# Softmax in five attention layers: subtraction of the maximum as a tensor pass, one exponential per unit, sums by VectorE

## The diff under test

The exponential no longer subtracts the maximum and no longer sums: one activation covers the four heads of a unit. A new pass over the whole unit subtracts the maxima: on VectorE straight out of PSUM where there are no position scores (layers 1, 3 and 4), on GpSimd in place where there are (layers 0 and 2, `lower`). VectorE sums the exponentials by a reduction, and no longer scales the maxima. With position scores VectorE's sums come two units behind its maxima, instead of one. The PSUM buffer of the scores is released by the subtraction and no more by the exponential (layers 1, 3 and 4). In layer 0 GpSimd no longer adds the mask for each unit: the position phase adds it to its constants (`mask`), from which VectorE stages the rows.

In the diff below `S_LAG` is 2 with position scores and 1 without, `BEFORE` is 2 in layer 0 and 0 elsewhere, `AHEAD` is 2, and `heads_first` is 3 in layers 0, 2, 3 and 4 and 2 in layer 1.

```diff
@@ -306,12 +306,14 @@
         late += [(w1, w["w1"]), (b1, w["b1"]), (w2, w["w2"])]
         late += [(rows[:, i, :], w[n]) for i, n in enumerate(("g1", "be1", "b2", "g2", "be2"))]
     if segments:
-        loads += [(seg_w, w["seg_w"]), (seg_c, w["seg_c"]), (seg_m8, w["seg_m"]), (neg_m, w["neg_m"])]
+        loads += [(seg_w, w["seg_w"]), (seg_c, w["seg_c"]), (seg_m8, w["seg_m"])]
     CONSTS = 3
     heads_first = HEAD_NARROW if not big else HEAD_POST if post else HEAD
     x_turn = X_TURN if pre else X_TURN_RAW
     k_turn = KEYS_TURN_POST if post else KEYS_TURN
     UNITS = UN + LAG + 2
+    S_LAG = 2 if pos is not None else 1
+    BEFORE = AHEAD if segments else 0
 
     with nc.Block() as block:
 
@@ -423,10 +425,15 @@
                 pool.wait_ge(seg_used.sem, seg_used.at(t, i))
                 nc.gpsimd.tensor_tensor(seg_t[:], over(seg_m[:], 1, G), over(seg_d[:, b, hs], 2, S2), ALU.mult
                                         ).then_inc(seg_inner.sem, 1)
-                pool.wait_ge(seg_inner.sem, seg_inner.at(t, 2 * i + 1))
-                nc.gpsimd.tensor_tensor(seg_t[:], seg_t[:], over(neg_m[:], 1, G), ALU.add).then_inc(seg_inner.sem, 1)
-                pool.wait_ge(seg_inner.sem, seg_inner.at(t, 2 * i + 2))
+                pool.wait_ge(seg_inner.sem, seg_inner.at(t, i + 1))
                 nc.gpsimd.tensor_tensor(pv, pv, seg_t[:], ALU.add).then_inc(seg_used.sem, 1)
+
+            def lower(t, i):
+
+                s = i % NB
+                sv = sc[:, s, :].rearrange("p (h k) -> p h k", h=G)
+                pool.wait_ge(found.sem, found.at(t, i + 1))
+                nc.gpsimd.tensor_tensor(sv, sv, over(mx[:, s, :], 2, keys), ALU.subtract).then_inc(lowered.sem, 1)
 
             def finish(t, i):
 
@@ -436,13 +443,18 @@
                     power(t, 18, stat[:, 1, :], stat[:, 2, :])
 
             def start(t):
-                for i in range(heads_first + AHEAD if segments else 0):
-                    add_segments(t, i)
+                for i in range(heads_first + BEFORE):
+                    if segments:
+                        add_segments(t, i)
+                    if pos is not None and i >= BEFORE:
+                        lower(t, i - BEFORE)
 
             def turn(t, first=False, last=False):
                 for i in range(UN):
                     if segments and i >= heads_first and i + AHEAD < UN:
                         add_segments(t, i + AHEAD)
+                    if pos is not None and heads_first <= i + S_LAG < UN:
+                        lower(t, i + S_LAG)
                     pool.wait_ge(summed.sem, summed.at(t, i + 1))
                     pool.wait_ge(p_turned.sem, p_turned.at(t, i + 1 - NB))
                     nc.gpsimd.tensor_tensor(pr[:, i % NB, :].rearrange("p (h k) -> p h k", h=G),
@@ -542,14 +554,9 @@
 
             def exponential(t, i):
 
-                act.wait_ge(maxed.sem, maxed.at(t, i + 1))
+                act.wait_ge(lowered.sem, lowered.at(t, i + 1))
                 act.wait_ge(probs.sem, probs.at(t, i + 1 - NB))
-                for c in range(G):
-                    hs = slice(c * keys, (c + 1) * keys)
-                    ins = nc.scalar.activation(ex[:, i % NB, hs], psS[i % 2][:, hs] if pos is None else sc[:, i % NB, hs],
-                                               ACT.Exp, bias=mx[:, i % NB, c:c + 1], scale=scale,
-                                               accum_out=sm[:, i % NB, c:c + 1])
-                ins.then_inc(exped.sem, 1)
+                nc.scalar.activation(ex[:, i % NB, :], sc[:, i % NB, :], ACT.Exp, scale=scale).then_inc(exped.sem, 1)
 
             def copy_probs(t, i):
                 act.wait_ge(p_turned.sem, p_turned.at(t, i + 1))
@@ -876,8 +881,8 @@
 
                 for i in range(heads_first):
                     soft(t, i)
-                    if i >= 1:
-                        sums(t, i - 1)
+                    if i >= S_LAG:
+                        sums(t, i - S_LAG)
 
             def project(t):
                 if big:
@@ -908,24 +913,27 @@
                 src = psS[i % 2][:, 0:GK].rearrange("p (h k) -> p h k", h=G)
                 dve.wait_ge(scored.sem, scored.at(t, i + 1))
                 dve.wait_ge(exped.sem, exped.at(t, i + 1 - NB))
+                sv = sc[:, s, :].rearrange("p (h k) -> p h k", h=G)
                 if pos is not None:
                     if segments:
                         dve.wait_ge(seg_used.sem, seg_used.at(t, i + 1))
                     else:
                         dve.wait_ge(pos_in[b % 2].sem, pos_in[b % 2].at(t, 16 * (b // 2 + 1)))
-                    sv = sc[:, s, :].rearrange("p (h k) -> p h k", h=G)
                     v.tensor_tensor(sv, src, p_sb[:, b % 2, G * g * WIN:G * (g + 1) * WIN].rearrange(
                         "p (h k) -> p h k", h=G)[:, :, 0:S2], ALU.add).then_inc(added.sem, 1)
                     dve.wait_ge(added.sem, added.at(t, i + 1))
                     src = sv
                 v.reduce_max(mx[:, s, :], src, AX_X).then_inc(found.sem, 1)
-                dve.wait_ge(found.sem, found.at(t, i + 1))
-                v.tensor_scalar(mx[:, s, :], mx[:, s, :], -scale, None, ALU.mult).then_inc(maxed.sem, 1)
+                if pos is None:
+                    dve.wait_ge(found.sem, found.at(t, i + 1))
+                    v.tensor_tensor(sv, src, over(mx[:, s, :], 2, keys), ALU.subtract).then_inc(lowered.sem, 1)
 
             def sums(t, i):
                 s = i % NB
                 dve.wait_ge(exped.sem, exped.at(t, i + 1))
                 dve.wait_ge(probs.sem, probs.at(t, i + 1 - NB))
+                v.reduce_sum(sm[:, s, :], ex[:, s, :].rearrange("p (h k) -> p h k", h=G), AX_X).then_inc(totalled.sem, 1)
+                dve.wait_ge(totalled.sem, totalled.at(t, i + 1))
                 v.reciprocal(rc[:, s, :], sm[:, s, :]).then_inc(summed.sem, 1)
 
             def finish(t, i):
@@ -986,12 +994,12 @@
                     step.end()
 
             def turn(t, first=False, last=False):
-                for i in range(heads_first - 1 if big else 0):
+                for i in range(heads_first - S_LAG if big else 0):
                     sums(t, i)
-                for i in range(heads_first, UN + 1):
+                for i in range(heads_first, UN + S_LAG):
                     if i < UN:
                         soft(t, i)
-                    sums(t, i - 1)
+                    sums(t, i - S_LAG)
                     if i == heads_first and not first:
                         residual(t - 1)
                     if post and not first:
@@ -1088,11 +1101,35 @@
         def _(pool):
             make_identity(nc, pool, ident, zeroed, made)
             nc.gpsimd.memset(ones[:], 1.0).then_inc(made, 1)
+            if neg:
+                pool.wait_ge(neg_in, 32)
+                nc.gpsimd.tensor_scalar(neg_m[0:R2], neg_m[0:R2], neg, 0.0, ALU.mult, ALU.add).then_inc(neg_made, 1)
+                pool.wait_ge(neg_made, 1)
+                pool.wait_ge(cst_copied, H)
+
+                def mask(t, s):
+                    nc.gpsimd.tensor_tensor(cst_m[0:R2, s % 2, :, :], cst[0:R2, :, bass.ds(first_at - 2 * s - t * 2 * AT_ONCE, WIN)],
+                                            over(neg_m[0:R2, bass.ds(t * AT_ONCE + s, 1), :].rearrange("p o j -> p (o j)"), 1, H),
+                                            ALU.add).then_inc(masked.sem, 1)
+
+                for s in range(AT_ONCE):
+                    if s >= 2:
+                        pool.wait_ge(staged.sem, staged.at(0, s - 1))
+                    mask(0, s)
+                with pool.Fori(1, turns) as t:
+                    for s in range(AT_ONCE):
+                        pool.wait_ge(staged.sem, staged.at(t, 0) + s - 1)
+                        pool.sem_inc(apart_c, 1)
+                        mask(t, s)
 
         @block.sync
         def _(sp):
             for t, src in loads:
                 sp.dma_start(t, src).then_inc(w_in, 16)
+            if neg:
+                for i in range(2):
+                    sp.dma_start(neg_m[batches * i:batches * (i + 1)].rearrange("p a j -> p (a j)"),
+                                 w["mask"][i:i + 1, :].broadcast_to([batches, pairs * WIN])).then_inc(neg_in, 16)
             if seg_out:
                 sp.wait_ge(seg_copied, 1)
                 sp.dma_start(seg_out[0], segs[:, 0, :]).then_inc(seg_stored, 16)
@@ -1186,10 +1223,13 @@
                     dve.wait_ge(multiplied.sem, multiplied.at(t, s + 1))
                     dve.wait_ge(stored[s].sem, stored[s].at(t, 0))
                     dve.sem_inc(apart_v, 1)
+                    if neg:
+                        dve.wait_ge(masked.sem, masked.at(t, s + 1))
                     for c, (a, b) in enumerate(SPLIT):
                         ins = v.tensor_tensor(
                             stage[0:R2, s, a:b, :], ps[s % 2][c][0:R2, 0:(b - a) * WIN].rearrange("p (n j) -> p n j", n=b - a),
```

(33 more changed lines are left out.)

## The program it belongs to

```python
# layer 0
ac = jnp.einsum('bqnd,bcnd->bnqc', q + content_bias, k)
bd = _rel_shift(jnp.einsum('bqnd,brnd->bnqr', q + position_bias, r), k.shape[1])
ef = jnp.einsum('bqnd,snd->bnqs', q + segment_bias, segment_encoding)
ef = jnp.where(segment_matrix[:, None], ef[..., 1:], ef[..., :1])
scores = (ac + bd + ef) / jnp.sqrt(jnp.float32(D))
scores = scores - NEG * content_mask
probs = jax.nn.softmax(scores, axis=-1)
attn = jnp.einsum('bnqc,bcnd->bqnd', probs, v)
# layer 2
attn = jax.nn.softmax((content + pos_shift) * scale, axis=-1)
# layers 1, 3 and 4: softmax of the scores (scaled in 3 and 4), no position scores
```

## The kernel as it stood

| phase | from to, us | length | PE busy | DVE busy | ACT busy | POOL busy | granted clock |
|---|---|---|---|---|---|---|---|
| pos0 | 0 to 227 | 227 | 185.95 | 124.01 | 27.47 | 0.86 | 0.97 |
| att0 | 227 to 1510 | 1283 | 1085.17 | 680.32 | 821.09 | 826.15 | 0.93 |
| att1 | 1510 to 2442 | 932 | 871.39 | 345.92 | 716.77 | 210.94 | 0.99 |
| pos2 | 2442 to 2646 | 204 | 168.06 | 114.34 | 23.59 | 0.65 | 0.96 |
| att2 | 2646 to 3698 | 1052 | 815.73 | 592.26 | 672.52 | 405.02 | 0.78 |
| att3 | 3698 to 4423 | 725 | 616.27 | 431.95 | 568.11 | 539.09 | 0.96 |
| att4 | 4423 to 5104 | 681 | 557.70 | 399.63 | 526.70 | 387.81 | 0.92 |
| moe | 5104 to 6042 | 938 | 922.28 | 335.03 | 400.94 | 16.96 | 0.99 |

### Its profile

How to read it: one execution, slowest core, us unless ns; L and a number is a source line. 1 busy time by engine, 2 the same in 40 slices (tenths; PEclk the granted TensorE clock), 3 DMA queues, 4 the chain that set the end, 5 groups by cost and what they waited for, 6 DMA issues and landing times. The chain is left out here.

```text
span 6042.5 us, 121907 instructions
## 1 busy us (share of the span) xinstructions
PE 5222.6 (86%) x33010; PEld 3505.6 (58%) x33010; DVE 3023.5 (50%) x7605; ACT 3757.2 (62%) x14586; POOL 2387.5 (40%) x2617
## 2 busy tenths in 40 slices
PE   8788888887899999877787776888878887999999
PEld 4465666665566666445555553444445555777777
DVE  5455555554333333555565564656556555333333
ACT  1366666665687787236666665888867886444444
POOL 0366666665222222023443443777755554000000
PEclk9999999998999999997777777999989998999999
DMA  5511111110100000561111110000000001000000
GB/s 178 178 46 47 43 47 47 45 44 28 30 19 17 14 19 14 171 187 51 54 58 51 54 55 15 19 17 19 16 27 22 25 22 50 7 10 9 9 10 7
DMA packets 245875, 269.07 MB, mean 45 GB/s; under 512 B 46336, under 2 KB 210368, under 8 KB 245440
## 3 DMA queue, kind: packets, MB, share of 16 engines
q1 hardware_dynamic: 225216, 258.78, 14.1%
q10 hardware_dynamic: 20480, 8.40, 0.5%
HBM read 160.15 MB, written 106.97 MB: 44 GB/s over the span
## 5 line engine op out<-in xcount | busy, mean ns | idle before, releaser
L448 POOL TENSOR_TENSOR att_pr<-att_ex,att_rc 128x308 f32<-128x308 f32 (+1 forms) x1280 | 1077.7, 842 | 1859.5 <-DVE att_rc L929 1847.5
L711 PE MATMUL att_psS<-att_k_bd,att_qT 128*128 128x154 f32 (+2 forms) x3584 | 1064.4, 406 | 215.1 <-ACT att_ex L549 146.2
L549 ACT ACTIVATE att_ex<-att_psS,att_mx 128x77 f32<-128x77 f32 (+1 forms) x3072 | 1013.3, 365 | 296.6 <-DVE att_mx L923 295.6
L549 ACT ACTIVATE att_ex<-att_sc,att_mx 128x77 f32<-128x77 f32 x2048 | 709.3, 351 | 419.2 <-DVE att_mx L923 417.3
L722 PE MATMUL att_psT<-att_ident,att_pr 128*77 128x128 f32 (+1 forms) x5120 | 823.6, 286 | 149.6 <-POOL att_pr L448 149.4
L722 PEld LDWEIGHTS att_psT<-att_ident,att_pr 128*77 128x77 f32 (+1 forms) x5120 | 673.0, 155 | 450.6 <-POOL att_pr L448 192.6
L557 ACT ACTIVATE att_pT<-att_psT 77x512 f32<-77x512 f32 (+1 forms) x1280 | 775.6, 606 | 202.6 <-PE att_psT L722 198.7
L711 PEld LDWEIGHTS att_psS<-att_k_bd,att_qT 128*128 128x128 f32 x3584 | 571.8, 203 | 382.1 <-ACT att_ex L549 178.8
L753 PE MATMUL att_psA<-att_wo,att_oT 128*128 128x128 f32 x3584 | 770.7, 322 | 0.0
L921 DVE TENSOR_REDUCE att_mx<-att_psS 128x4 f32<-128x308 f32 (+1 forms) x768 | 421.3, 549 | 619.3 <-PE att_psS L711 556.6
L549 ACT ACTIVATION_READ_ACCUMULATOR att_ex<-att_psS,att_mx 128x1 f32 x3072 | 709.8, 232 | 0.0
(11 more groups left out here) (178 smaller groups left out, 7359.4 us busy)
## 6 DMA issues: line engine op xcount, KB each, us to landing
shifted_scores<-pos_stage SPq DMA_DIRECT2D x256, 312.0 KB, 4.1
att_p_sb<-shifted_scores SPq DMA_DIRECT2D x128, 623.5 KB, 3.9
att_x_raw<-x SPq DMA_DIRECT2D x64, 256.0 KB, 2.9
att_x_res<-x SPq DMA_DIRECT2D x64, 256.0 KB, 2.8
x<-att_h SPq DMA_DIRECT2D x48, 256.0 KB, 2.7
x<-att_x_new SPq DMA_DIRECT2D x32, 256.0 KB, 2.4
att_kvT<-in_ctxT SPq DMA_DIRECT2D x48, 154.0 KB
pos_xi<-in_x ACTq DMA_DIRECT2D x128, 32.0 KB, 3.7
```

What stands on the lines that cost most here:

```text
L448: nc.gpsimd.tensor_tensor(pr[:, i % NB, :].rearrange("p (h k) -> p h k", h=G), ex[:, i % NB, :].rearrange("p (h k) -> p h k", h=G), over(r ...
L549: ins = nc.scalar.activation(ex[:, i % NB, hs], psS[i % 2][:, hs] if pos is None else sc[:, i % NB, hs], ACT.Exp, bias=mx[:, i % NB, c:c + ...
L711: mm = pe.matmul(psS[i % 2][:, j * W:(j + 1) * W], qT[:, m, b * P:(b + 1) * P], k_bd[:, m, b, :] if big else k_bd[:, b % 2, G * g:G * (g + ...
```

## On the chip

Slower: a run takes 8.5% more time than it did.

The changed kernel takes 6560.28 us (median of 4 runs, 6557.98 to 6561.15) against 6049.68 us for the kernel before (4 runs beside it): a ratio of 1.0845 with a 95% interval of 1.0829 to 1.086, 511 us slower. The profiled execution spans 6556.0 us.

| phase | before | after | difference | forecast |
|---|---|---|---|---|
| pos0 and pos2 | 430.7 | 440.7 | +10.0 | +8 |
| att0 | 1282.7 | 1560.0 | +277.3 | +165 |
| att1 | 931.9 | 945.3 | +13.4 | -25 |
| att2 | 1052.2 | 1150.7 | +98.5 | -60 |
| att3 | 725.2 | 814.5 | +89.3 | +45 |

The account below looks back on a forecast made before the run. ScalarE is no phase's only bound; GpSimd paces mid-turn att0, VectorE becomes att3's bound. 165 + 45 - 25 - 60 - 30 + 8 = +103, plus perhaps 10 for clock: 6163 us, 8 times in 10 between 6040 and 6280.

Parts of the forecast that it names:

- att0, +165 forecast: att0: GpSimd idling costs 210 us, shorter projections give back some 45 us, so the phase grows by 165 us.
- The step that GpSimd would idle some 1.2 us in units 3 to 13: att0: subtraction behind its own unit's segment terms needs VectorE's addition and maximum first; 11 units of 16 turns, 210 us.
- The 45 us that shorter projections were to give back: att0: projections, where ScalarE was late, get shorter and give back some 45 us.
- A lower clock: att0: TensorE waits more and gets a lower clock, adding perhaps 10 us to the total.
- att2, -60 forecast: att2: fewer TensorE waits on ScalarE and behind GpSimd's probabilities give back 60 us, though a GpSimd pass joins the chain.
- TensorE waits less on ScalarE: att1, att2 and att4: shorter TensorE waits, also behind GpSimd's probabilities, give back 25, 60 and 30 us.
- the GpSimd pass that joins the chain: att2: a GpSimd pass joins the chain; mentioned beside the 60 us expected back, with no size of its own.
- att3, +45 forecast: att3: two more VectorE passes of about 689 ns raise its busy time from 432 to some 715 us; phase +45.
- That VectorE would become the bound of att3: att3: VectorE, busy some 715 us, becomes the bound with its gaps, +45 us.
- att1 and att4, -25 and -30 forecast: att1 and att4: TensorE waits less on ScalarE and behind GpSimd's probabilities, giving back 25 and 30 us.
- The stated other side: Att2 gains 200 us from shorter exponential and higher clock, att3 loses nothing: 5968 us; any faster result got 0.15.

## Afterwards

### Why the prediction was wrong

The kernel was forecast at 6163 us, slower by 113 us, and measured at 6560.28, slower by 511 and outside the range of 6040 to 6280. The direction was right and the size was not: the passes added on GpSimd were charged for too little of the waiting that their place in the order brings.

**The main cause.** In layers 0 and 2 the subtraction is a GpSimd pass in the middle of the softmax, in a list of fixed order in which the probabilities of an older unit stand behind it. With the subtraction on VectorE there instead (and the sums one unit behind the maxima, not two) the kernel took 6223 us: 337 of the 511 us. Order alone, with the pass left on GpSimd, gave back 214 us: 109 in att0 with the segment terms one unit earlier, and then 63 there and 42 in att2 with the older unit put first. The second cause is VectorE's summation in layers 1, 3 and 4: with the sums alone back on ScalarE the kernel took 6427 us, 133 us less (152 in these three phases; the untouched att2 was 19 us longer in that run).

**att0, +165 forecast, +277 measured.** The step that GpSimd would idle some 1.2 us in units 3 to 13, between the segment terms and the subtraction of the same unit, was right in mechanism: the trace shows 1.20 us, and a unit of 4.07 us for 3.04. Three terms of the sum were mis-sized. The idle time was put at 210 us; GpSimd waited 336.0 us for the maxima in att0, since nothing was counted for the rest of the turn. The 45 us that shorter projections were to give back did not show: TensorE's longest wait on ScalarE there, for the copy of the projected values, was 37.1 us before and 40.5 after. A lower clock was put at 10 us; TensorE's busy time in att0 rose by 119 us for as many matmul instructions, and how much of that lengthened the phase no run separates. With the segment terms one unit earlier the units in the middle of a turn lost most of their wait, yet att0 fell by only 109 us: the longer waits of a turn stayed, and the last two grew to 2.79 us, the first of them where TensorE had a feed-forward product of 3.74 us to do ahead of the new unit's scores.

**att2, -60 forecast, +98 measured.** Here the step itself failed: "TensorE waits less on ScalarE" was true (84.5 us for its copies before, 40.0 after), but the GpSimd pass that joins the chain was named and given no price, and the gain went to a new wait. TensorE waits 240.2 us for GpSimd's probabilities in att2, 43.5 before. The probabilities of unit i now stand behind the subtraction for unit i + 2, which needs the scores of unit i + 2, which TensorE makes only after it has transposed the probabilities of unit i - 2: by the program's order this closes a loop over two units, where the scores run three ahead of the transposes. VectorE's order, which sums unit i behind the maxima of unit i + 2, does the same. Putting the older unit first on GpSimd and VectorE, with the same passes, took 42 us from att2 and 63 from att0. In att2 another 45 us separate this from the kernel with the subtraction on VectorE: this may be the pass with its two handovers, which is not shown, since that kernel also has other orders.

**att3, +45 forecast, +89 measured, and att1 and att4, -25 and -30 forecast, +13 and +25 measured.** That VectorE would become the bound of att3 was right in the middle of a turn: maximum, subtraction, sum and inverse stand back to back, 0.69 + 0.69 + 0.68 + 0.18 us, 2.21 us a unit. Its busy time rose to 677 us, less than the forecast 715, but it was without work for another 138 of the phase's 815 us (72 of them waiting for scores), where the forecast had left 55 (725 + 45 - 715). In att1 and att4 the step "TensorE waits less on ScalarE" gave too much. In att1 only 13.1 us of waits for the exponential and 11.8 for the probabilities were there to be gained, and the second rose to 32.4. In att4 the wait for the exponential, 70.8 us, became one of 62.4 us for VectorE's subtraction. With the sums alone back on ScalarE att1 fell by 23, att3 by 94 and att4 by 35 us, and all three were shorter than before. It was the sum, not the subtraction, that cost here. The page "VectorE: DVE Perf Modes" of the Trainium skill says in "Rules for kernel authors" to minimize the number of VectorE operations rather than of semaphores; on the number of operations the trace agrees: the extra pass of 0.68 us shows in full in the 2.21 us, and with the sum on ScalarE a unit took 1.42; what the semaphores cost no run here shows.

**What the change did gain.** Moving the mask to the position phase alone, with the softmax as before, gave 5988.92 us, 1.0% faster, with att0 58 us shorter. That gain lies inside the measured loss: against this kernel the new softmax costs att0 336 us. Of these, 109 come back with earlier segment terms and 63 more with the older unit first. In the kernel with the subtraction on VectorE, 85 are left; how these divide between VectorE's two passes and the chain was not tried.

**The stated other side**, a gain of 200 us in att2 from the shorter exponential and a higher clock, did not come: att2 became longer and its granted clock is 0.78 before and after.

### What to carry to other kernels

Where engines work through fixed lists, ask of every new pass not only how long it takes and on which engine, but what stands behind it in that list, and which unit's data it waits for: a pass for a newer unit in front of an older unit's work takes away distance of the pipeline (here the older unit put first, with the same passes, gave back 105 us). Relieving an engine is worth only what others wait for it; here ScalarE's busy time fell by 1009 us (3757.2 to 2748.5) and TensorE's waits moved to GpSimd. A sum that an exponential gives on the side is cheap beside a pass on an engine that has just become the bound, and a change in several parts can hide a gain, like that of the mask, which was found here only by running one part alone.

### What the runs showed of the hardware

TensorE was slower after some of its waits. In att0 the granted clock, a mean over its two levels of 2.4 and 1.2 GHz, fell from 0.93 to 0.87, and att0's TensorE busy time rose from 1085 to 1204 us for the same 6784 matmul instructions; with the mask moved alone the clock was 0.95 and the busy time 1061. In att2, where TensorE also waited more, the clock stayed at 0.78 and the busy time at 816 us. Three groups of matmuls of one turn of att0 in the kernel after, before and after a wait for the probabilities, and the stretch between the last two (its length, busy times, then granted clock, DMA share and GB/s):

```profile
935.26 0.69 PE L718 MATMUL att_psS<-att_k_bd,att_qT 128*128 128x154 f32 x4
938.42 0.95 PE L729 MATMUL att_psT<-att_ident,att_pr 128*77 128x128 f32 x4 [2.47 <-POOL att_pr L460]
...
941.36 1.04 PE L718 MATMUL att_psS<-att_k_bd,att_qT 128*128 128x154 f32 x4
...
939.30:941.30 2.00, 2.00 (x13) 1.67 (x13) 1.26 (x3) 0.98 (x2) 0.80 (x2) 0.50 0.00 0
```

Four matmuls of the same line and shape take 0.69 us before a wait of 2.47 us and 1.04 after it. The granted clock was 1.00 from 935.00 to 938.40 us, up to the end of the wait, and 0.50, the lower level, in the stretch shown.

A VectorE pass was held up beside a GpSimd pass, and another was not; these are two pairs in att3 of the kernel after:

```profile
4537.13 1.90 POOL L414 TENSOR_TENSOR att_k_bd<-att_kT,att_own 128x1024 f32<-128x1024 f32 x1
4537.23 2.34 DVE L834 TENSOR_TENSOR att_x_nrm<-att_x_raw,att_stat 128x512 f32<-128x512 f32 x1
...
4543.06 1.90 POOL L414 TENSOR_TENSOR att_k_bd<-att_kT,att_own 128x1024 f32<-128x1024 f32 x1
4543.31 0.68 DVE L935 TENSOR_REDUCE att_sm<-att_ex 128x4 f32<-128x512 f32 x1
```

The pass with two inputs in SBUF, started 0.10 us behind GpSimd's, took 2.34 us, where the shortest of the same line and shape took 0.69; the reduction with one input there took 0.68 as elsewhere. The page "SBUF — State Buffer" of the Trainium skill states in "Who interferes with whom" that a VectorE instruction with two SBUF inputs contends with a GpSimd one that reads SBUF, and that one with at most one SBUF input, outside VectorE's two-port modes, does not; both pairs agree with it. In the kernel after none of the 1280 sums took longer than 0.68 us and none of the 768 subtractions out of PSUM longer than 0.69. The subtraction in layers 0 and 2, tried on VectorE, reads scores and maxima from SBUF: it took 0.48 us at the shortest, 0.60 in the mean and 1.44 at the longest.
